# A mixture's router with its bias in one product per quarter, its quarters in another order, and eight of ten tile fetches issued one block later

### What is the reference?

```python
logits = jnp.einsum('btd,ed->bte', x, router_w) + router_b
topk_val, topk_idx = jax.lax.top_k(logits, 2)
weights = jax.nn.softmax(topk_val, axis=-1)
...
h = jnp.einsum('btd,efd->btef', x, fc1_w) + fc1_b
h1, h2 = jnp.split(h, 2, axis=-1)
y = jnp.einsum('bteh,edh->bted', silu(h1) * h2, fc2_w) + fc2_b
out = jnp.einsum('bted,bte->btd', y, cw)     # cw: the weights at the two chosen experts
```

### What does the change do?

The router's bias goes into one product per quarter, of one partition by 32 columns (the bias repeated for four tiles), ahead of the four products of the tiles, and ahead of PE's wait for `xT`. On DVE, the statistics of quarters 2 and 3 move up by a place each, and quarter 1's search, page count and places move ahead of quarter 2's and 3's normalising. On PE, quarter 1's ranks move ahead of the turn of quarter 2. SP fetches two groups in the router's block and the other eight at the beginning of the tiles' block. Both blocks are opened with `no_gpsimd_drain=True`.

```diff
-                block = st.enter_context(nc.Block())
+                block = st.enter_context(nc.Block(no_gpsimd_drain=True))       # the router's block, and the tiles' block
...
-                    for m in range(NG0):
-                        if m >= XS:
-                            sp.wait_ge(x_in[m % XS], 16 * (m // XS))
+                    for m in range(AHEAD0):                                    # AHEAD0 = 2
                         sp.dma_start(xin[:, m], xg[:, m * QT:(m + 1) * QT, :]).then_inc(x_in[m % XS], 16)
...
                     normalise(1)
+                    stats_of(2)
                     search(0)
-                    stats_of(2)
+                    stats_of(3)
                     count_pages(0)
-                    stats_of(3)
                     place(0)
+                    search(1)
                     normalise(2)
-                    search(1)
+                    count_pages(1)
+                    place(1)
                     normalise(3)
-                    count_pages(1)
                     search(2)
-                    place(1)
...
                     def logits(q):
-                        pe.wait_ge(xT_ready, q + 1)
                         if q >= 2:
                             pe.wait_ge(searched, q - 1)
-                        for j in range(QT):
-                            pe.matmul(ps[:, LG[q % 2], j * E0:(j + 1) * E0], xT[:, q % 2, j * P:(j + 1) * P], W("rw0"),
-                                      start=True, stop=False)
-                            last = pe.matmul(ps[:, LG[q % 2], j * E0:(j + 1) * E0], ones_row, W("rb0", 1),
-                                             start=False, stop=True)
+                        pe.matmul(ps[:, LG[q % 2], 0:QT * E0].rearrange("p (t e) -> p t e", t=QT), ones_row,
+                                  W("rb0", 1).unsqueeze(1).to_broadcast([1, QT, E0]), start=True, stop=False,
+                                  skip_group_check=True)
+                        pe.wait_ge(xT_ready, q + 1)
+                        for j in range(QT):
+                            last = pe.matmul(ps[:, LG[q % 2], j * E0:(j + 1) * E0], xT[:, q % 2, j * P:(j + 1) * P],
+                                             W("rw0"), start=False, stop=(j == QT - 1), skip_group_check=True)
...
                     page_rows(0)
+                    ranks(1)
                     turn(2)
+                    page_rows(1)
                     logits(2)
                     turn(3)
-                    ranks(1)
-                    page_rows(1)
                     logits(3)
...
                 def _(sp):                                                     # the tiles' block
+                    xg = x_spread.rearrange("(n p) d -> p n d", p=P)
+                    for m in range(AHEAD0, NG0):
+                        if m >= XS:
+                            sp.wait_ge(x_in[m % XS], 16 * (m // XS))
+                        sp.dma_start(xin[:, m], xg[:, m * QT:(m + 1) * QT, :]).then_inc(x_in[m % XS], 16)
```

More of the change, by code:

```diff
@@ L45 @@
 FIRST0 = 12
+AHEAD0 = 2
 UNITS0 = 2 * NG0
@@ L1150, in moe0_tiles @@
                 yg = ysorted.rearrange("(n p) d -> p n d", p=P)
-                block = st.enter_context(nc.Block())
+                block = st.enter_context(nc.Block(no_gpsimd_drain=True))
                 @block.sync
                 def _(sp):
+                    xg = x_spread.rearrange("(n p) d -> p n d", p=P)
[3 more added lines that the diff above has]
+                        sp.dma_start(xin[:, m], xg[:, m * QT:(m + 1) * QT, :]).then_inc(x_in[m % XS], 16)
                     for m in range(NG0):
```

### What did one profiled run look like?

One profiled execution on the slowest core, in us unless ns is written; L12 is line 12 of the kernel. 1 busy time (PEld: TensorE's weight loads), 2 busy tenths in 40 slices (PEclk: granted clock), 3 DMA queues, 4 the chain that ended last, 5 costly groups with the idle time before them and its releaser, 6 DMA issues. The chain is left out here.

```text
span 762.9 us, 12207 instructions
## 1 busy us (share of the span) xinstructions
PE 516.9 (68%) x3442; PEld 447.0 (59%) x3442; DVE 436.2 (57%) x1632; ACT 322.4 (42%) x878; POOL 308.0 (40%) x324
## 2 busy tenths in 40 slices
PE   1775643865666599697988899731099999999000
PEld 1441223764554599676977788620099998788000
DVE  1766855554551266767898988875033335566322
ACT  1103558321011388555756566301077775554000
POOL 7201102211367005455035666667500036555774
PEclk9887866875555699869999999965599999999555
DMA  6200004433981513201001111111366665543321
GB/s 202 62 1 0 0 28 195 191 139 110 427 345 52 142 43 91 68 18 38 3 14 37 38 40 43 39 38 58 104 162 172 169 186 163 146 124 106 100 65 52
DMA packets 68672, 76.54 MB, mean 100 GB/s; under 512 B 7800, under 2 KB 59256, under 8 KB 67200
## 3 DMA queue, kind: packets, MB, share of 16 engines
q1 hardware_dynamic: 59904, 57.93, 23.0%
q0 software_dynamic: 8704, 17.85, 8.2%
HBM read 41.94 MB, written 34.08 MB: 100 GB/s over the span
## 5 line engine op out<-in xcount | busy, mean ns | idle before, releaser
L2115 POOL DMA_INDIRECT g_got<-y_sorted,n_pos x96 | 91.3, 951 | 118.0 <-DMA y_sorted<-t_y 79.5
L1463 POOL DMA_INDIRECT x_spread<-s_xn_all,n_pos x96 | 95.3, 992 | 58.9 <-DVE n_pos L1674 29.9
L2280 DVE TENSOR_TENSOR t_a<-t_act,ps 128x512 f32<-128x512 f32 x48 | 33.0, 687 | 90.1 <-ACT t_act L2226 88.7
L2154 PE MATMUL ps<-t_xT,t_wgu 128*128 128x128 f32 x640 | 79.2, 278 | 0.0
L2154 PEld LDWEIGHTS ps<-t_xT,t_wgu 128*128 128x128 f32 x640 | 75.8, 194 | 0.2 <-ACT t_xT L2197 0.2
L2250 DVE SCALAR_TENSOR_TENSOR h<-g_got,n_wts,h 128x128 f32<-128x128 f32 x96 | 33.7, 351 | 40.5 <-DMA g_got<-y_sorted,n_pos 33.8
L1919 PE MATMUL ps<-w_pT,w_vp 128*128 128x256 f32 x128 | 41.3, 406 | 14.4 <-DVE w_pT L1571 14.4
L2174 PE MATMUL ps<-wexp,t_a 128*128 x320 | 42.9, 277 | 4.3 <-DVE t_a L2280 4.3
L2174 PEld LDWEIGHTS ps<-wexp,t_a 128*128 128x128 f32 x320 | 39.0, 192 | 10.4 <-issue 10.4
L2226 ACT ACTIVATE t_act<-ps 128x512 f32<-128x512 f32 x48 | 28.7, 597 | 37.2 <-PE ps L2154 28.1
L2127 PE MATMUL ps<-csb,t_xin 128*128 128x128 f32 x160 | 24.7, 280 | 24.1 <-DMA t_xin<-x_spread 24.1
(11 more groups left out here) (349 smaller groups left out, 1382.9 us busy)
## 6 DMA issues: line engine op xcount, KB each, us to landing
wexp<-in_w SPq DMA_DIRECT2D x8, 1536.0 KB
x_spread<-c_zeros SPq DMA_DIRECT2D x20, 512.0 KB, 2.6
t_xin<-x_spread SPq DMA_DIRECT2D x40, 256.0 KB, 3.3
y_sorted<-t_y SPq DMA_DIRECT2D x40, 256.0 KB
m_w<-in_w SPq DMA_DIRECT2D x2, 1536.0 KB
m_xin<-x_spread SPq DMA_DIRECT2D x10, 256.0 KB, 4.9
y_sorted<-x_y SPq DMA_DIRECT2D x10, 256.0 KB
x_spread<-s_xn_all,n_pos POOLq DMA_INDIRECT x96
```

Of the source, the lines that this page charges most:

```text
L1463: pool.indirect_dma_start(x_spread, bass.IndirectOffsetOnAxis(ap=pos[:, s, k, j:j + 1], axis=0), xn_all[:, s * AT + j, :], None).then_inc( ...
L2115: pool.indirect_dma_start(got[:, t % SLOTS, k, :], None, ysorted[0:groups * QT * P, :], bass.IndirectOffsetOnAxis(ap=pos[:, t // 2, k, t % ...
L2154: last = pe.matmul(ps[:, 2 + 2 * s + part, j * P:(j + 1) * P], wgu[:, m % 3, j, part * F1:(part + 1) * F1], xT[:, m % 2, j, :], start=True ...
L2280: dve.tensor_tensor(a[:, s].rearrange("p t q -> p (t q)"), act1[:, s].rearrange("p t q -> p (t q)"), ps[:, 3 + 2 * s, :], ALU.mult).then_i ...
```

### What were the times without the change?

| | |
|---|---|
| median of 3 runs | 766.96 us (765.19 to 770.48) |
| the profiled execution's time | 764.73 us |
| its span | 762.9 us |
| its mean granted TensorE clock | 0.808 |

### What did the forecast say?

The prediction took the chain ending the router's block, paced by POOL's scatters and then SP's ten fetches, as the bound; 5.26 + 2.26 + 4.32 = 11.84 us off the 766.96 median gave 755.1, range 751.5 to 760.0.

### Faster or slower?

The edit saved 1.0% of the run time.

The changed kernel takes 759.46 us (median of 17 runs, 755.60 to 762.89), the kernel before 767.11 (17 runs, 762.07 to 771.45): ratio 0.990, interval 0.9878 to 0.9922. The measured time lies in the range (751.5 to 760.0), 0.54 us from its slow end; the gain of 7.65 us is about two thirds of the 11.84 us forecast. The profiled execution of after took 760.14 us, with a span of 758.3.

What follows compares the result with a forecast made beforehand.

Steps and rivals of the forecast that it cites:

- The head: Router: the first scatter starts 5.26 us earlier, 4.19 from bias products and 1.07 from statistics moved.
- quarter 3's statistics: On DVE in the router, they stood in front of quarter 0's `place`; moving them saves 1.07 us.
- 8 passes: 2.10 us: Router on PE: each quarter loses four bias products at 0.262 us a pass; two quarters ahead of the ranks give 4.19.
- rival 3: Router: bias product stays on the path (1.05 us), scatter or DVE wait takes 1 to 2; 757 to 758.5; 0.10 with rival 5.
- The wait for quarter 1: POOL in the router: the 2.56 us wait for quarter 1's places shrinks to the usual 0.30, saving 2.26 us.
- rival 5: Router: first scatters still wait for something misplaced, above all quarter 1's places; up to 2.26 us back, 757.4; 0.10 with rival 3.
- Rival 2: Router: scatters go no faster while the weights load, losing 10.5 us, so 765.6 and no change; chance 0.06.
- SP's fetches: Between router and tiles: with two fetches ahead of the barrier, the first transposes follow after 2.98 us, saving 4.32 us.
- rival 1: Router's end: SP leaves the block only with its fetches landed, so 2.8 us less gain, 757.9; chance 0.08.
- Dropping POOL's drain costs nothing that I can see: Ends of the router's and tiles' blocks: the drain lay beside other work, so nothing was taken for it.
- if a later stage gives time back: Sign of a wrong prediction; past the router every stage was expected as before, about 11.8 us earlier.
- Rival 4: TensorE's full clock comes later or never in the tiles; kernel slower, near 810 if it never rose; chance 0.04.

Runs made afterwards that it cites:

- e12: The kernel before with only the new order of quarters on DVE and PE, the bias still in eight products per quarter; 762.63 us, ratio 0.9937.
- e11: The kernel before with only the bias in one product per quarter, ahead of PE's wait; 758.91 us, ratio 0.9878.
- e9: The changed kernel with POOL's drain back at the end of both the router's and the tiles' block; 753.37 us, ratio 0.9814.
- e1: The kernel before, run again unchanged; 766.51 us, ratio 1.0018.
- e4: The changed kernel with all ten fetches and both drains as before, so only the bias product and quarters' order changed; 759.74 us, ratio 0.9916.
- e5: The changed kernel with POOL's drain back at the end of the tiles' block only; 753.55 us, ratio 0.9828.
- e6: The changed kernel, both blocks without the drain, with one drain written as POOL's last instruction in the tiles' block; 755.49 us, ratio 0.9835.
- e8: The changed kernel with POOL's drain back at the end of the router's block only; 753.09 us, ratio 0.9814.
- the last four: The final set of runs, e9 to e12, of which the kernel with fetches divided and both drains kept, against before, took 761.65 us.

### Why was the prediction right or wrong?

**The head** was right and under-sized. Forecast 5.26 us, measured 5.91. The 1.07 us of quarter 3's statistics came to 1.06 (e12); the bias, 4.19 in the sum, to 4.86 (e11). The term that was mis-sized is "8 passes: 2.10 us": I took off eight passes at 0.262 us and left the other eight at that price, but eight like ones in a row take 0.216 each. The 16 passes of a quarter took 4.19 us before and its eight take 1.73 now, so a quarter saves 2.46 and two save 4.92. The bias product hid in PE's idle time, as taken, so rival 3 did not come.

**The wait for quarter 1** was right (2.26; 2.37 from the two stage lengths), and rival 5 did not come: no scatter waits for its places but the first. I did not see that either half of the router's edit alone would have removed it.

**Rival 2** fell: 1.27 us from scatter to scatter under 0.97 DMA load, with a backlog of about 0.25 MB that does not grow. The rule of the Trainium skill that I weighed there (DMA: Bandwidth & Descriptors, Queues, rings and completion order) agrees with these rows.

**SP's fetches** were right: 4.32 forecast, 4.75 in the profile of after and 4.2 to 4.5 in the others. SP left the block with its fetches in flight, so rival 1 fell too.

**The step that failed** is "Dropping POOL's drain costs nothing that I can see ... I take nothing for it." I named the cover and looked for the drain where it had been, and not for the next drain on the same engine. A drain that is dropped leaves its work to the next one; here that stands directly ahead of the root on which attention's first product waits. It makes the first product 2.94 us late and the rest of attention 3.5. With the two long scatters, which come of dropping both blocks' drains and for which the sum had no term either, attention is 4.8 us longer than in e9. With both drains kept (e9) the kernel takes 753.37: a ratio of 0.9814, where the forecast, 755.1 over 766.96, is 0.9845. That e9 comes out better than the forecast is in part luck: 2.9 us of it is attention's clock, which no term of the sum foresaw. The chain up to the tiles was followed rightly; what I had not followed is POOL past it. One of the prediction's own signs of being wrong came, "if a later stage gives time back".

That the measured time lies in the range all the same is luck: its slow end was set for rivals 1, 3 and 5, none of which came.

**Rival 4**, the clock, was placed wrongly. In the tiles it rose 6.4 us behind PE's start (5.5 before, forecast within 6), and that stage is 0.4 us longer. The other loss to it lies in the second mixture, 1.0 us. Its rule in the Trainium skill (TensorE: Matmul & The Clock Gate, Part 1: The HAM clock gate) agrees in kind: in after the rise in attention came 3.5 us later than in e9, as PE's work did. That before, with PE as busy, rose 3 us later than e9 stays open here.

What stays open: why the rise in attention comes at 16.6 to 17.8 us in before, e1 and e4 and at 14.6 to 14.8 in e5, e6, e8 and e9, which start alike; why two scatters are long where no block's end has drained POOL; and the 2 us by which the last four gain too much. The untouched stages ahead of the router begin it anywhere from 183.7 to 189.2 us, so a single profile's span says little to within 5 us.

### What carries over to other kernels?

Before a block's end loses its GpSimd drain, look for the next drain on POOL and ask who waits behind it; keep the drain at a block's end wherever POOL is idle anyway. The best version here is the changed router and the divided fetches with one of the two drains or both (e5, e8, e9: 753.1 to 753.6 us, which the runs do not tell apart). Judge such an edit by stage lengths, each against its own start, since 13 us won in one stage and several given back in later ones look like one middling result in the median.

### What did the runs show of the hardware that I had not expected?

A drain on POOL behind undrained indirect DMAs took 4.09 us of idle time with 48 of them and 1.47 with 16, with POOL idle for 8.8 us ahead of it in both: idle time alone does not pay it off. Eight float32 passes of the same kind in a row begin 0.216 us apart at half clock, where alternation with bias passes of one partition made it 0.262. And with no drain at either block's end, two scatter issues some 200 us into the next block took about 1.73 and 1.57 us, where the kernels with a drain at either end have one of 1.20 to 1.33 and 0.96 around it; a drain written out did not remove them.
